# Turning on TensorE in two 64-row halves that write two banks, probabilities and queries or keys side by side

## The diff under test

A turning of four 128x128 pieces becomes eight: each piece is turned in two halves of 64 rows (64 tokens), rows 0 to 63 into bank 3 (PS_TURN) and rows 64 to 127 into bank 4. The probabilities take columns 0 to 255 of both banks, the queries or keys columns 256 to 511 of both. Both turnings stand together in the slot, ahead of the feed forward's part: the probabilities' where it stood, the queries' or keys' moved up to it. The ScalarE copies read from two banks. Because both kinds now share both banks, the copy of the probabilities also waits for the turning of the queries or keys, and the turning of the probabilities also waits for the copies of the queries or keys. The layout of probs_T in SBUF goes from (piece, query) to (half, piece, query).

```diff
-        probs_T = q_buf[:, 2 * PAIRS * P:].rearrange("p (a j q) -> p a j q", a=4, j=4)
+        probs_T = q_buf[:, 2 * PAIRS * P:].rearrange("p (a x n) -> p a x n", a=4, x=2)
...
-        PS_QKT, PS_S, PS_PT, PS_S_ODD, PS_FF = 3, 4, 5, 6, 7
+        PS_TURN, PS_S, PS_S_ODD, PS_FF = 3, 5, 6, 7
...
                     act.wait_ge(pT_ready, G + 1)
                     after(act, o_ready, duos(it, u, s, KEEP_P) - 1)
-                    act.copy(probs_T[:, (s - KEEP_P) % 4, :, :],
-                             ps[:, PS_PT, :].rearrange("p (j q) -> p j q", j=4)).then_inc(pT_kept, 1)
+                    if in_body(nominal, u, s, KEEP_QK):
+                        act.wait_ge(qkT_ready, K - KEEP_QK + 1)
+                    act.copy(probs_T[:, (s - KEEP_P) % 4, :, :], ps[:, PS_TURN:PS_TURN + 2, 0:TURNED]).then_inc(pT_kept, 1)
...
+                    turned = ps[:, PS_TURN:PS_TURN + 2, TURNED:2 * TURNED].rearrange("p x (j t) -> p x j t", j=4)
                     if cs < 2:
-                        act.copy(q_T[:, cu % 2, 4 * cs:4 * cs + 4, :],
-                                 ps[:, PS_QKT, :].rearrange("p (j t) -> p j t", j=4)).then_inc(q_ready, 1)
+                        act.copy(q_T[:, cu % 2, 4 * cs:4 * cs + 4, :].rearrange("p j (x t) -> p x j t", x=2), turned
+                                 ).then_inc(q_ready, 1)
                     else:
                         j = cs - 2
-                        act.copy(k_T[:, 4 * j:4 * j + 4, WINDOW + P * cu:WINDOW + P * (cu + 1)],
-                                 ps[:, PS_QKT, :].rearrange("p (j t) -> p j t", j=4)).then_inc(k_ready, 1)
+                        act.copy(k_T[:, 4 * j:4 * j + 4, WINDOW + P * cu:WINDOW + P * (cu + 1)]
+                                 .rearrange("p j (x t) -> p x j t", x=2), turned).then_inc(k_ready, 1)
...
+                turn_half_rows(it, nominal, u, s, K)
+                feed_forward(it, nominal, u, s)
+                if (nominal, u, s) == (TURNS, 3, 1):
+                    for b in range(BATCHES - 1):
+                        tail(b)
+            def turn_half_rows(it, nominal, u, s, K):
+
+                if in_body(nominal, u, s, KEEP_QK):
+                    blocks_before, last_s = BLOCKS * it + (SLOTS * u + s - KEEP_QK) // SLOTS, (s - KEEP_QK) % SLOTS
+                    after(pe, q_ready, 2 * blocks_before + min(last_s + 1, 2))
+                    after(pe, k_ready, 2 * blocks_before + max(last_s - 1, 0))
                 if in_body(nominal, u, s, TURN_P):
                     G = K - TURN_P
                     pe.wait_ge(probs_ready, G + 1)
                     after(pe, pT_kept, G)
                     for j in range(4):
-                        last = nc.tensor.transpose(ps[:, PS_PT, P * j:P * (j + 1)], probs[:, (s - TURN_P) % SLOTS, j, :],
-                                                   ident)
+                        for side in range(2):
+                            rows = slice(QT * side, QT * (side + 1))
+                            last = nc.tensor.transpose(ps[:, PS_TURN + side, QT * j:QT * (j + 1)],
+                                                       probs[rows, (s - TURN_P) % SLOTS, j, :], ident[rows, rows])
                     last.then_inc(pT_ready, 1)
-                feed_forward(it, nominal, u, s)
-                if (nominal, u, s) == (TURNS, 3, 1):
-                    for b in range(BATCHES - 1):
-                        tail(b)
-                if in_body(nominal, u, s, 4):
-                    c = K - 4
+                if in_body(nominal, u, s, TURN_QK):
+                    c = K - TURN_QK
                     pe.wait_ge(rotated_ready, c + 1)
-
-                    blocks_before = BLOCKS * it + u - 1
-                    if s < 3:
-                        after(pe, q_ready, 2 * blocks_before + min(s, 2))
-                    after(pe, k_ready, 2 * blocks_before + max(s - 2, 0))
+                    if in_body(nominal, u, s, KEEP_P):
+                        pe.wait_ge(pT_kept, K - KEEP_P + 1)
                     for j in range(4):
-                        last = nc.tensor.transpose(ps[:, PS_QKT, P * j:P * (j + 1)],
-                                                   rotated[:, s, P * j:P * (j + 1)], ident)
+                        for side in range(2):
+                            rows = slice(QT * side, QT * (side + 1))
+                            last = nc.tensor.transpose(ps[:, PS_TURN + side, TURNED + QT * j:TURNED + QT * (j + 1)],
+                                                       rotated[rows, s, P * j:P * (j + 1)], ident[rows, rows])
                     last.then_inc(qkT_ready, 1)
```

More of the change, by code:

```diff
@@ L63 @@
 DUO = 2
+TURNED = 256
 PIECES = 8
@@ L302, in gate_bank @@
         def gate_bank(t, j):
-            return (PS_FF, PS_S, PS_PT)[j] if ends(t) else PS_FF
+            return (PS_FF, PS_S, PS_TURN + 1)[j] if ends(t) else PS_FF
         def lin_bank(t, j):
@@ L308, in w2_bank @@
         def w2_bank(t):
-            return PS_PT if ends(t) else PS_FF
+            return PS_TURN + 1 if ends(t) else PS_FF
         def duos(it, u, s, lag):
@@ L1039, in slot @@
                                     values[:, at:at + DHEAD],
-                                    probs_T[:, (s - VALUES + side) % 4, j, second * QT:(second + 1) * QT],
+                                    probs_T[:, (s - VALUES + side) % 4, second, QT * j:QT * (j + 1)],
                                     start=(second == 0 and j == 0), stop=(second == 1 and j == 3), skip_group_check=True)
```

## What the kernel has to compute

```python
def attn_layer(x, Wqkv, qs, ksc, Wo):
    q, k, v = jnp.split(x @ Wqkv, 3, -1)          # 3 x 1024 columns, 16 heads of 64
    q = l2norm(q) * qs
    k = l2norm(k) * ksc
    q = q * cos * scale + rotate_half(q) * sin * scale
    k = k * cos * inv + rotate_half(k) * sin * inv
    sim = jnp.einsum('bhwie,bhwje->bhwij', bq, bk2) * QK_SCALE   # windows of 32 against 64 keys
    attn = jax.nn.softmax(jnp.where(mask, -jnp.finfo(sim.dtype).max, sim), -1)
    out = jnp.einsum('bhwij,bhwje->bhwie', attn, bv2)
    return out @ Wo
for i in range(6):
    x = attn_layer(shift_tokens(x), Wqkv[i], ...) + x
    x = ffn_layer(shift_tokens(x), ln_g[i], ln_b[i], W1[i], b1[i], W2[i], b2[i]) + x
```

## Where the time went without the edit

| | before |
|---|---|
| median of 3 runs | 1930.83 us (1930.39 to 1932.61) |
| profiled execution | 1929.74 us, span 1928.0 us, granted clock 0.986 |
| PE matmul busy | 1716.6 us (89%), 18564 instructions |
| PE weight load busy | 1198.5 us (62%) |
| VectorE busy | 1555.1 us (81%) |
| ScalarE busy | 1557.9 us (81%) |
| GpSimd busy | 1021.7 us (53%) |

### Its profile

The page is one execution under the profiler, slowest core; times in us unless marked ns, Lnnn a source line. Parts: engine busy times, 40 slices in busy tenths (PEclk is TensorE's granted clock), DMA queues, the critical chain, the costliest instruction groups (busy, mean ns, idle before and its releaser), DMA issues.

```text
span 1928.0 us, 54925 instructions
## 1 busy us (share of the span) xinstructions
PE 1716.6 (89%) x18564; PEld 1198.5 (62%) x18564; DVE 1555.1 (81%) x3369; ACT 1557.9 (81%) x5312; POOL 1021.7 (53%) x1838
## 2 busy tenths in 40 slices
PE   2589999899899899999998998998999999989986
PEld 2466666666666666666666666666666666666653
DVE  6698887887888778878878878887788788788863
ACT  3388978978879889789789788898897897897872
POOL 1176555556556456455555565564565555555530
PEclk9699999999999999999999999999999999999998
DMA  3011111111111111111111211111111111111110
GB/s 102 22 37 32 33 34 28 35 47 39 30 36 29 29 39 45 37 28 30 36 28 45 47 28 30 36 27 42 39 35 36 28 22 39 38 27 27 23 22 22
DMA packets 56087, 66.90 MB, mean 35 GB/s; under 512 B 15431, under 2 KB 34501, under 8 KB 55813
## 3 DMA queue, kind: packets, MB, share of 16 engines
q1 hardware_dynamic: 55812, 63.40, 13.9%
HBM read 18.41 MB, written 1.05 MB: 10 GB/s over the span
## 4 chain that ended last, share of the span: by engine, by line
PE 41%; DVE 25%; ACT 18%; issue 14%; POOL 1%; SPq 0%; DMA 0%; ACTq 0%; DVEq 0%; POOLq 0%
PE ps L1104 9%; ACT exps L682 8%; PE ps L1089 8%; PE ps L1019 5%; DVE sin_part L843 4%; DVE neg_max L831 4%; DVE ps L864 4%; PE ps L1063 3%; PE ps L1127 3%; PE ps L1079 3%; PE ps L1037 3%; PE ps L1011 2%; DVE norm L850 2%; ACT gate_sb L657 2%; ACT q_buf L652 2%
## 5 line engine op out<-in xcount | busy, mean ns | idle before, releaser
L682 ACT ACTIVATE exps<-ps,neg_max 128x96 f32<-128x96 f32 x1536 | 509.2, 357 | 120.9 <-DVE neg_max L831 120.9
L547 POOL TENSOR_TENSOR probs<-exps,inv_sum 128x384 f32<-128x384 f32 x384 | 318.7, 830 | 334.1 <-DVE inv_sum L910 333.0
L571 POOL TENSOR_TENSOR rotated<-rotated,twice_inv_norm 128x512 f32<-128x512 f32 x384 | 401.1, 1045 | 28.4 <-POOL twice_inv_norm L533 0.9
L682 ACT ACTIVATION_READ_ACCUMULATOR exps<-ps,neg_max 128x1 f32 x1536 | 338.8, 221 | 0.0
L843 DVE TENSOR_TENSOR sin_part<-ps,rot 128x256 f32<-128x256 f32 x768 | 286.4, 415 | 9.0 <-ACT squares L713 9.0
L831 DVE TENSOR_REDUCE neg_max<-ps 128x4 f32<-128x384 f32 x384 | 208.8, 544 | 95.7 <-PE ps L1019 95.0
L1089 PE MATMUL ps<-wqkv_high,shifted_low 128*128 128x512 f32 x576 | 268.4, 466 | 11.9 <-DVE rotated L879 6.8
L879 DVE TENSOR_TENSOR rotated<-ps,sin_part 128x512 f32<-128x512 f32 x384 | 264.8, 690 | 14.3 <-PE ps L1079 4.3
L1079 PEld LDWEIGHTS ps<-const,rotated 128*128 128x128 f32 x1536 | 185.0, 141 | 130.2 <-issue 127.5
L864 DVE TENSOR_TENSOR ps<-ps,rot 128x512 f32<-128x512 f32 x384 | 264.6, 689 | 0.5 <-issue 0.5
L850 DVE TENSOR_REDUCE norm<-squares 128x8 f32<-128x512 f32 x384 | 259.5, 676 | 0.0
(11 more groups left out here) (163 smaller groups left out, 3043.6 us busy)
## 6 DMA issues: line engine op xcount, KB each, us to landing
v_first<-v_last SPq DMA_DIRECT2D x192, 128.0 KB, 2.2
v_first<-v_last SPq DMA_DIRECT2D x190, 64.0 KB, 2.1
wqkv_raw<-in_L_ffn_Wqkv_dram SPq DMA_DIRECT2D x48, 192.0 KB, 2.5
wo_sb<-in_L_ffn_Wo_dram SPq DMA_DIRECT2D x6, 512.0 KB, 5.1
shifted<-stream SPq DMA_DIRECT2D x24, 128.0 KB, 2.4
shifted<-stream SPq DMA_DIRECT2D x24, 127.8 KB, 2.3
w_sb<-in_L_ffn_W_dram SPq DMA_DIRECT2D x6, 341.0 KB
out_dram<-x_tok SPq DMA_DIRECT2D x4, 256.0 KB, 2.5
```

The costliest lines, as they stand in the source:

```text
L547: pool.tensor_tensor(probs[:, g, :, WINDOW:P], exps[:, g % 2, :, :], inv_sum[:, g % 2, :].rearrange("p (j k) -> p j k", k=1) .to_broadcast ...
L571: pool.tensor_tensor(rotated[:, cs, :].rearrange("p (h d) -> p h d", h=8), rotated[:, cs, :].rearrange("p (h d) -> p h d", h=8), twice_inv ...
L682: last = act.activation(exps[:, s % 2, j, :], ps[:, scores_bank(s), j * KT:(j + 1) * KT], ACT.Exp, bias=neg_max[:, s % 2, j:j + 1], accum_ ...
```

## On the chip

Run time went up by 8.2%.

| | before | after |
|---|---|---|
| median | 1930.61 us (1930.06 to 1932.61, 4 runs) | 2090.63 us (2089.33 to 2092.55, 4 runs) |
| ratio | | 1.0822, 95% interval 1.0806 to 1.0839 |
| span, granted clock | 1928.0 us, 0.986 | 2088.8 us, 0.927 |
| PE busy, instructions | 1716.6 us, 18564 | 1760.0 us, 21636 |
| PE weight load busy | 1198.5 us | 1106.3 us |

What follows compares the result with a forecast made beforehand. It took TensorE as the busiest engine, with 41% of the chain of waits, and VectorE and ScalarE each 81% busy. The sum was 1931 - 40 - 20 + 20 = 1891 us, range 1850 to 1935.

Steps and rivals of the forecast that it cites:

- The sum's term for the new wait: The probabilities' turning also waits for a second ScalarE copy: 0.6 us in 24 to 48 slots, about 20 us added.
- The pace of the halves: TensorE's turnings: 38 ns a half, 0.30 us a turning instead of 0.46, saving 0.16 us.
- 40 us on the path: The two turning lines, together about 116 us of the chain of waits, shrink by a third: about 40 us saved.
- 20 us from ScalarE's wait: ScalarE's 102.6 us wait for the queries' or keys' turning goes; a fifth, 20 us, is gained.
- The counter-case: Weight load sets 55 ns or more a half, turning saves nothing, TensorE awaits ScalarE's second copy: about 1945 us (slower: 0.21).

## Looking back

### Why the prediction failed: it priced the new wait at one copy, and the Gelu stands in front of that copy

**The main cause.** The change makes the turning of the probabilities wait for ScalarE's copy of the queries or keys, and puts both turnings ahead of the feed forward's matmuls. In one slot of each turn ScalarE has the feed forward's Gelu, with two table loads of 1.28 us around 1.48 us, in front of that copy. TensorE then stops for 3.1 us, and the linear matmuls, which VectorE needs, start behind the copy instead of during the Gelu. With only the Gelu put behind the copy, the changed kernel took 1954.8 us instead of 2090.6; with only those matmuls put ahead of the turnings, 1951.6 us. Either edit takes back 136 to 139 of the 160 us. The kernel before with only the wait added took 2071.9 us, and with only the move 2054.6 us: each alone is enough.

**The sum's term for the new wait: wrong by a factor of six to seven.** It forecast 20 us, a 0.6 us copy in 24 to 48 slots. The count was about right, 23 stops, and the size was wrong: from one copy of the probabilities to the next, the stretch behind the stop grew from 3.73 to 9.58 us, 133 us over all turns. The forecast took the length of the copy and did not look at what stands ahead of it in ScalarE's list, although the timeline of before shows the keys' copy 4.1 us behind the start of the first table load. Nor did it follow the queue behind the wait: TensorE's list is in order, so the linear matmuls waited with the turning, and VectorE with them for 4.94 us.

**No term for the clock.** The prediction priced the wait as time stood still and nothing behind it. A stop of 3.1 us was followed by 10.2 us at 0.53 of the full clock; pairs of feed forward matmuls took 2.05 us instead of 1.02. The changed kernel with the stop filled by useless matmuls kept its clock (1.00 in the 10 us behind) and took 2006.3 us: 84 of the 160 us are the clock, not the stop. That is one run, but the kernel with the change's order and waits and whole turnings bears it out turn by turn: behind equal stops of 3.0 us the stretch took 6.17 us where the clock stayed up and 9.8 us where it fell. The clock is also why the changed kernel has more TensorE busy time (1760.0 against 1716.6 us) with shorter turnings.

**The pace of the halves: nearly right.** 0.30 us a turning of eight halves was forecast in place of 0.46 us. In the medians the probabilities' turnings went from 0.44 to 0.30 us and the queries' or keys' from 0.46 to 0.34 us, so each of the 768 saves 0.12 to 0.14 us and not 0.16, about 100 us in all. The Trainium skill's page "TensorE: Matmul & The Clock Gate" says in the section "Why this matters for your kernels" that matmuls with few rows, placed in different row groups, run concurrently. The rows fit this but don't show it alone, as no run times a half by itself: a half that streams 64 columns took 36 to 43 ns where a whole piece of 128 columns took 109 to 116, so a pair gains 1.4 to 1.5 and not 2. What holds the pace there, the weight load of 128 columns or something else, no run separated.

**"40 us on the path": wrong.** With the linear matmuls put ahead of the turnings, which repairs the stop, TensorE's busy time was 1671.5 us, 45 us under that of before, and the kernel was still 20 us slower than before. Of the 16 slots of a turn, one became shorter by 0.17 us that stayed as long as before when only the order was changed, 4 us in all. Against whole turnings with the same order and waits the halves do a little better, 7 us in all outside the stretch behind the stop. Elsewhere TensorE waits longer for the same things: in front of the scores' mask matmul, for ScalarE's exponentials, 56.8 us instead of 36.7, and without a named releaser in front of the value products, 71.0 us instead of 53.0. ScalarE is the engine that is full: in 7 of the 16 slots it was idle for less than 1 us over all turns together, before and in the repaired kernel alike. Two of these slots, the same piece of a turn, of before and of the repaired kernel (busy us of PE, PEld, DVE, ACT and POOL, then PEclk, DMA share and GB/s):

```profile
983.12:990.48 7.36, 7.18 (x80) 5.09 (x76) 7.26 (x18) 7.36 (x29) 6.92 (x14) 1.00 0.12 28
992.60:999.96 7.36, 6.64 (x98) 4.53 (x94) 7.26 (x18) 7.36 (x30) 6.93 (x14) 1.00 0.13 30
```

TensorE has 0.54 us less to do, ScalarE is busy for all 7.36 us in both (VectorE for 7.26), and the piece takes as long.

The share of a line in the chain said where the time passed; it did not say what the next engine had left.

**"20 us from ScalarE's wait": wrong.** The wait of 102.6 us for the queries' or keys' turning did go. But in the repaired kernel ScalarE's wait for VectorE's row maxima, the next thing in its list, rose from 120.9 to 227.5 us, by 107 us. In the two slots in which ScalarE had waited for the keys' turning, beside the output projection, it was idle for 170 us over all turns before and for 170 us in the repaired kernel: it arrives earlier at the same late input. And the move has a price that the forecast left out: the feed forward's w2 matmuls stand behind the turning, and VectorE waits for them 55.8 instead of 32.9 us. In every kernel with the move the slot behind these matmuls is 0.95 us longer, 23 us in all, and with the added wait alone it isn't. The next two slots give 8 us back, and two others add 8 us, 5 of them in a slot that is longer with the new wait and not with the move; less the 4 us that the halves bring, that makes 19 of the 20 us. No run moves this one slot back.

**The counter-case.** It named the right wait, TensorE on ScalarE's second copy, but bound it to slow halves and priced the two at 1945 us. Halves of 38 ns and a time of 2091 us came together.

**What stays open.** With the change's order and waits, whole turnings took 2068.5 us and halves 2090.6. The traces show that the difference is the clock: it was low for 10.2 us behind 22 of 23 stops with the halves (mean granted clock 0.927) and behind 9 of 23 with whole turnings (0.949), where it didn't fall at all behind 6. Why it falls more often with the halves is open. So is what the halves would bring without the new waits and the move: no run has them alone.

### What to carry to other kernels

Before a wait on another engine's instruction is added, read that engine's list backwards from it, in every kind of slot: its price is all that stands ahead of it, and everything behind the waiting instruction in its own queue pays as well. On TensorE a stop can cost twice, once as a stop and once as matmuls at half the clock behind it. When operations are grouped to free an engine that is busy but shares the path with others, ask first which engine is full in those stretches; here it was another one, and about 100 us less of turning on TensorE bought 4 to 7. To find the place, compare two traces by the distances between the starts of one instruction that the change didn't move.

### What the runs showed of the hardware

- One stop of TensorE of 3.1 us a turn cost more by the low clock that followed (84 us over the turns) than by itself (55 us), and 12 useless matmuls in each stop took the clock's part away: 2090.6 to 2006.3 us in one run. I had not expected a kernel to gain 84 us by doing more work.
- Stops of equal length didn't end alike. Behind 23 stops of 3.0 us in one execution the clock was low for 10.2 us 9 times, stayed up 6 times and was low for a shorter time 8 times; behind stops of 2.6 us it was low for 10.2 us in 11 turns and stayed up in 4.
- Transposes of 64 x 128 fp32, two row halves into two banks, ran at 36 to 43 ns each (0.29 to 0.34 us for eight) against 109 to 116 ns for a whole 128 x 128.
- ScalarE's copy took the same from two banks as from one: 619 ns mean after against 626 ns before for the probabilities.
